# Row sums of the edge-count matrix on another engine, and two smaller moves ahead of them

## The chip, the cores and the metric

The kernel runs on one core of a Trainium2 chip. The metric is the device time of one execution in microseconds; the median of the runs counts. PE is TensorE, DVE VectorE, ACT ScalarE, POOL GpSimd and SP SyncE.

## What is computed

Four graph layers on 6250 nodes of 128 features and 100000 edges (src, dst), each followed by a residual and a layer norm. The change concerns the second layer, and in it the degree `d_v` alone:

```python
# hyperedges: he_idx = dst (2500 of them have a weight), node_idx = src
d_v = segment_sum(hyperedge_weight[he_idx], node_idx, num_segments=num_nodes)
d_v = clip(d_v, 1.0, None);  d_v_inv_sqrt = d_v ** (-0.5)
x_prime = x * d_v_inv_sqrt[:, None]
he_feat = segment_sum(x_prime[node_idx], he_idx, num_segments=num_he) * (hyperedge_weight / d_e)[:, None]
out = segment_sum(he_feat[he_idx], node_idx, num_segments=num_nodes) * d_v_inv_sqrt[:, None]
return out @ W.T + b
```

An edge whose dst is 2500 or more counts with the weight of the last hyperedge, since a gather past the end takes the last one.

## The kernel before

The nodes lie in 49 blocks of 128 (`NB`). Each edge is one row of a tile of 128 edges. The program is a row of phases with a barrier of all engines behind each; within a phase every engine has its own list of instructions, and semaphores alone set the order between them. Five phases matter here.

- **prepare** (L112) loads the edges, builds a bf16 histogram of dst on PE from one-hots that DVE makes, and computes per edge the high and low part of src (`m.shi`, `m.slo`; src = 128 shi + slo) and `m.himask`, 1 where dst is 2500 or more (L269).
- **starts** (L683) computes where each bucket begins.
- **bucket** (`bucket_edges`, L724) sorts the edges by block of src: POOL scatters 784 tiles with an indirect DMA each (L777), for which ACT writes the places and the edge's three columns (weight, dst, src) into the row. Beside it DVE ranks two more parts of the edges (`rank_columns`), and then makes one-hots for a second histogram, `m.chi`: the number of edges of each node with dst of 2500 or more. Per half turn of eight tiles DVE compares the high parts (L796), multiplies by `himask` (L799) and writes eight one-hots of 128x128 of the low part (L801), all in f32; PE multiplies them into one bank of PSUM (L814). SP fetches the edge attributes for the next scatters, and at the end waits until every scatter has landed (L748).
- **lists** (`bucket_lists`, L990): SP loads the three columns of all sorted edges, 832 tiles of 128 rows of 12 bytes, into `m.meta` in four DMAs (L1006). DVE's first seven instructions (L1014 to L1023) don't need them; L1027 and what follows do.
- **build** (`build_counts`, L1070) makes the matrix of edge counts, 49 blocks of 128 src x 2560 dst, one block after the other. For each block the bounds of its lists of tiles are read into registers (`lists`, L1091, on DVE and on PE). Then, tile by tile, DVE writes two one-hots (L1181 of the source, 128x128, L1183 of the destination, 128x512 or 128x1024) into one of two buffers, and PE multiplies them into one or two of five banks of PSUM (L1154). When a part of the block is closed, ACT copies its banks into a row buffer in SBUF (L1124), one of two (`rows[e]`), and SP stores the whole row block to HBM (L1102). From the same row buffer POOL multiplies with the hyperedge weights, `product = rows[e] * m.hwrow` (L1114, 128x2560), and one block later ACT sums the product along its rows into column b of `m.dv` (L1130, an Identity with `accum_out`). At the end DVE adds the part of `m.chi`, takes the maximum with 1 (L1188, L1189), ACT the root and DVE the reciprocal.

The counts that set this order: ACT may copy into a row buffer when its store has landed and the product that read it has been made (`stored`, `multiplied`); POOL may multiply when all five banks are copied (`emptied`) and the sum before has been taken (`weighed`). DVE's list holds nothing of this: it waits for PE's use of the one-hot buffers (`used`) alone.

Of the kernel before, what the change touches and what calls it, by code (L numbers as in the profile page):

```python
# [111 lines left out]
def prepare(nc, m, a):  # L112
# [8 lines left out]
    with phase(nc, "prepare", "filled loaded_edges loaded_rows counted loaded_x loaded_w iota dve hw_row consts nat transposed evacuated "  # L121
# [64 lines left out]
        def _(v):  # L186
# [12 lines left out]
            step(V.memset(m.zerof[:, :], 0.0))  # L199
# [69 lines left out]
            step(V.tensor_scalar(m.himask, m.dst2, float(M), None, ALU.is_ge))  # L269
# [454 lines left out]
def bucket_edges(nc, m, a):  # L724
# [3 lines left out]
    lo = m.gather[:, 0:U * P].rearrange("p (t n) -> p t n", n=P)  # L728
    hi = m.cumhi
    with phase(nc, "bucket", f"attr*{NQ} meta*{NQ} idx_ready scattered*{NQ} ranked ready used_half weighed dve started") as (S, block):  # L730
# [3 lines left out]
        def _(sp):  # L734
# [12 lines left out]
            for q in range(NQ):  # L747
                sp.wait_ge(S["scattered"][q], NI * 16 * QT)  # L748

# [35 lines left out]
        def _(v):  # L785
# [4 lines left out]
            with v.Fori(0, NI) as i:  # L790
                for h in range(2):
# [3 lines left out]
                    hh = hi[:, h * HALF:(h + 1) * HALF, :]  # L795
                    V.tensor_tensor(hh, m.shi[:, cols].unsqueeze(2).to_broadcast([P, HALF, NB]),  # L796
                                    m.iota[:, 0:NB].unsqueeze(1).to_broadcast([P, HALF, NB]), ALU.is_equal).then_inc(S["weighed"], 1)
                    v.wait_ge(S["weighed"], i * 2 + h + 1)
                    V.tensor_tensor(hh, hh, m.himask[:, cols].unsqueeze(2).to_broadcast([P, HALF, NB]), ALU.mult).then_inc(S["ready"], 1)  # L799
                    for k in range(HALF):  # L800
                        V.tensor_scalar(lo[:, h * HALF + k, :], m.iota[:, :], m.slo[:, bass.ds(i * U + h * HALF + k, 1)],  # L801
                                        None, ALU.is_equal).then_inc(S["ready"], 1)
# [5 lines left out]
        def _(pe):  # L808
            nc.tensor.matmul(m.ps[:, 7, 0:NB], m.zerof[:, :], m.zerof[:, 0:NB], start=True, stop=False).then_inc(S["started"], 1)
            with pe.Fori(0, NI) as i:  # L810
                for h in range(2):
                    for k in range(HALF):
                        pe.wait_ge(S["ready"], i * 2 * (HALF + 1) + h * (HALF + 1) + k + 2)
                        last = nc.tensor.matmul(m.ps[:, 7, 0:NB], lo[:, h * HALF + k, :], hi[:, h * HALF + k, :],  # L814
# [3 lines left out]
            nc.tensor.matmul(m.ps[:, 7, 0:NB], m.zerof[:, :], m.zerof[:, 0:NB], start=False, stop=True).then_inc(S["used_half"], 1)  # L818
# [171 lines left out]
def bucket_lists(nc, m, a):  # L990
# [10 lines left out]
    with phase(nc, "lists", "meta dve cmp marked counted taken listed rows") as (S, block):  # L1001
        @block.sync
        def _(sp):
            for k in range(META):
                t0, n = k * (BT // META), BT // META
                sp.dma_start(m.meta[:, t0:t0 + n, :],  # L1006
                             a.bucketed[t0 * P:(t0 + n) * P, DE:DE + 3].rearrange("(t p) d -> p t d", p=P)).then_inc(S["meta"], 16)
            sp.wait_ge(S["meta"], 16 * META)

        @block.vector  # L1010
        def _(v):
# [12 lines left out]
            v.wait_ge(S["meta"], 16 * META)  # L1024
# [45 lines left out]
def build_counts(nc, m, a):  # L1070
# [9 lines left out]
    with phase(nc, "build", "iota dve ready used summed emptied stored*2 multiplied weighed degree root") as (S, block):  # L1080
# [26 lines left out]
        @block.gpsimd  # L1107
        def _(pool):
            nc.gpsimd.iota(iotaI, pattern=[[1, WB]], base=0, channel_multiplier=0).then_inc(S["iota"], 1)

            def body(b, e, u):
                hold(pool, S["emptied"], b * NK + 2 * NK)
                hold(pool, S["weighed"], b + 2)
                nc.gpsimd.tensor_tensor(product, rows[e], m.hwrow[:, :], ALU.mult).then_inc(S["multiplied"], 1)  # L1114
            walk(pool, body)

        @block.scalar
        def _(act):
            def body(b, e, u):
                act.wait_ge(S["stored"][e], u * 16 + 16)  # L1120
                act.wait_ge(S["multiplied"], b + 1)
# [3 lines left out]
                if not isinstance(b, int):  # L1125
                    add(b - 1)

            def add(b):
                act.wait_ge(S["multiplied"], b + 3)
# [631 lines left out]
```

## Time and profile before

| | us |
|---|---|
| median of 3 runs | 7166.35 (7164.99 to 7174.1) |
| the profiled execution | 7181.12 |
| its span | 7179.3 |
| busy in the span: PE, DVE, ACT, POOL | 4074.1, 3560.4, 1242.4, 3799.4 |
| bucket: first and last scatter issued | 475.0, 1526.3 |
| build: first one-hot, degree taken up | 1650.70, 2743.76 |

The rows further down are of three kinds. A row of a group names the line, the engine, the operation, output and input with their sizes, the count, then busy us and the mean ns of one, then the idle time ahead of them and what ended it. A row in order of time begins with its start and its length in us; the bracket at its end is the time for which the engine had been idle, and who ended it ("issue" is time in which it waited for nothing that the profile shows). A row of a stretch gives the busy time of each engine in it with the count of instructions, the granted clock of TensorE as a share of 2.4 GHz, the share of the DMA engines and GB/s. `TENSOR_LOAD` on DVEq is a load of registers by DVE's sequencer.

### The profile page before, as it was taken

How to read it: one execution, taken by the hardware profiler on the slowest of the kernel's cores; microseconds unless marked ns; L12 is line 12 of the kernel's file. 1: busy time of each engine (PE TensorE's matmuls, PEld its weight loads, DVE VectorE, ACT ScalarE, POOL GpSimd, SP SyncE). 2: the span in 40 equal slices, each digit the busy share in tenths (PEclk: the TensorE clock that was granted, in tenths of full speed). 3: DMA queues.
4: the chain of work that ended last, by engine and by line, in shares of the span. 5: the costliest groups of instructions: out<-in, count | busy, mean ns of one | idle time of the engine just before them, and what ended most of it. 6: DMA issues, size and time to landing. Idle time of an engine off the chain costs nothing. (4 is left out here: it accounts for less than half of the span.)

```text
span 7179.3 us, 100051 instructions
## 1 busy us (share of the span) xinstructions
PE 4074.1 (57%) x16921; PEld 2603.6 (36%) x16950; DVE 3560.4 (50%) x11628; ACT 1242.4 (17%) x3951; POOL 3799.4 (53%) x3662
## 2 busy tenths in 40 slices
PE   0700990004555557858668566646666646878785
PEld 0400990001111113434333343423443325777773
DVE  4967770006667763131330212144444456888886
ACT  0000000001222221000020000010000015666663
POOL 0027777731222226747500677747777735777771
PEclk9999999996666768969779555555555558999996
DMA  8411111171111116747347111111111114444442
GB/s 137 66 37 46 49 50 53 53 32 44 58 59 61 55 61 211 259 140 259 131 141 261 45 52 53 52 45 52 52 52 53 52 40 115 129 129 129 129 128 37
DMA packets 674751, 647.60 MB, mean 90 GB/s; under 512 B 495848, under 2 KB 564441, under 8 KB 655638
## 3 DMA queue, kind: packets, MB, share of 16 engines
q1 hardware_dynamic: 546182, 379.55, 19.4%
q0 software_dynamic: 128384, 266.34, 13.2%
q10 hardware_dynamic: 144, 1.28, 0.1%
q14 instruction: 29, 0.24, 0.0%
q8 instruction: 12, 0.20, 0.0%
HBM read 502.61 MB, written 144.27 MB: 90 GB/s over the span
## 5 line engine op out<-in xcount | busy, mean ns | idle before, releaser
L777 POOL DMA_INDIRECT bucketed_edges<-edge_rows,idx x784 | 813.5, 1038 | 705.3 <-issue 673.3
L1321 POOL DMA_INDIRECT gathered<-node_table_xq,idx x832 | 801.2, 963 | 375.1 <-issue 235.9
L359 POOL DMA_INDIRECT gathered<-node_table,idx x816 | 773.9, 948 | 300.6 <-issue 196.6
L374 PE MATMUL ps<-onehots,gathered 128*128 128x128 f32 x1632 | 642.3, 500 | 440.8 <-DMA gathered<-node_table,idx 438.7
L1154 PE MATMUL ps<-onehots 128*128 128x512 bf16 x1152 | 471.0, 491 | 434.5 <-DVE onehots L1183 432.7
L1114 POOL TENSOR_TENSOR gathered<-gathered,side_rows 128x2560 f32<-128x2560 f32 x49 | 273.8, 5587 | 819.6 <-ACT gathered L1130 802.0
L616 POOL DMA_INDIRECT gathered<-node_table,idx x588 | 556.1, 946 | 215.2 <-issue 137.5
L478 POOL DMA_INDIRECT gathered<-node_table,idx x576 | 545.0, 946 | 219.5 <-issue 161.0
L428 PE MATMUL ps<-gathered,junk 128*128 128x512 f32 x1182 | 586.7, 604 | 129.1 <-DMA gathered<-edge_counts 128.9
L374 PEld LDWEIGHTS ps<-onehots,gathered 128*128 128x128 f32 x1632 | 407.3, 311 | 675.7 <-DMA gathered<-node_table,idx 675.4
L631 PE MATMUL ps<-onehots,gathered 128*128 128x128 f32 x1176 | 467.6, 501 | 293.9 <-DMA gathered<-node_table,idx 293.8
L1183 DVE TENSOR_SCALAR onehots<-junk,side_rows 128x1024 bf16<-128x1024 f16 (+1 forms) x722 | 498.4, 690 | 7.2 <-issue 0.4
L389 DVE TENSOR_SCALAR onehots<-iota,off_t,ew_t 128x128 f32<-128x128 f32 x832 | 246.8, 371 | 476.9 <-PE ps L374 475.6
L814 PE MATMUL ps<-gathered 128*128 128x49 f32 x1568 | 334.7, 413 | 252.2 <-DVE gathered L801 252.2
L631 PEld LDWEIGHTS ps<-onehots,gathered 128*128 128x128 f32 x1176 | 294.3, 311 | 467.2 <-DMA gathered<-node_table,idx 467.2
L1181 DVE TENSOR_SCALAR onehots<-iota_b,side_rows,bF 128x128 bf16<-128x128 bf16 x722 | 290.6, 403 | 316.8 <-issue 169.1
L814 PEld LDWEIGHTS ps<-gathered 128*128 128x128 f32 x1568 | 334.6, 333 | 252.4 <-DVE gathered L801 252.4
L529 DVE TENSOR_TENSOR onehots<-ps,off_t 128x512 f32<-128x512 f32 x152 | 104.6, 691 | 594.5 <-PE ps L494 584.8
L1410 PE MATMUL ps<-Wh,eT 128*128 128x128 f32 x1664 | 371.0, 308 | 49.1 <-issue 47.3
L1154 PEld LDWEIGHTS ps<-onehots 128*128 128x128 bf16 x1152 | 84.4, 103 | 817.6 <-DVE onehots L1183 816.8
L647 DVE TENSOR_TENSOR onehots<-ps,off_members 128x512 f32<-128x512 f32 x150 | 103.6, 692 | 525.0 <-PE ps L631 525.0
L1411 PE MATMUL ps<-side_rows,ohT 128*128 x1664 | 358.6, 301 | 0.0
(368 smaller groups left out, 7141.6 us busy)
## 6 DMA issues: line engine op xcount, KB each, us to landing
gathered<-edge_counts SPq DMA_DIRECT2D x99, 1280.0 KB
edge_counts<-gathered SPq DMA_DIRECT2D x49, 1280.0 KB
gathered<-node_table,idx POOLq DMA_INDIRECT x1980
bucketed_edges<-edge_rows SPq DMA_DIRECT2D x52, 544.0 KB, 11.0
edge_rows<-bucketed_edges SPq DMA_DIRECT2D x208, 128.0 KB
gathered<-edge_counts SPq DMA_DIRECT2D x48, 512.0 KB
side_rows<-edge_counts SPq DMA_DIRECT2D x48, 512.0 KB
edge_rows<-in_edge_attr_dram SPq DMA_DIRECT2D x108, 128.0 KB
```

Of the source, the lines that this page charges most:

```text
L359: nc.gpsimd.indirect_dma_start(g[:, k, :], None, table, bass.IndirectOffsetOnAxis(m.idx[:, k:k + 1], 0)).then_inc(S["landed"][k], 16)
L374: last = nc.tensor.matmul(m.ps[:, q, e * P:(e + 1) * P], g[:, k, :], m.oh[:, k, :], start=True, stop=True)
L428: mm = nc.tensor.matmul(m.ps[:, k, :], m.junk[:, j, :], row_piece(m, j, k), start=first, stop=False)
L478: nc.gpsimd.indirect_dma_start(g[:, k, :], None, a.table, bass.IndirectOffsetOnAxis(m.idx[:, k:k + 1], 0)).then_inc(S["landed"][k], 16)
L616: nc.gpsimd.indirect_dma_start(g[:, k, :], None, a.table, bass.IndirectOffsetOnAxis(m.idx[:, k:k + 1], 0)).then_inc(S["landed"][k], 16)
L631: last = nc.tensor.matmul(m.ps[:, q, 0:P], g[:, k, :], m.oh[:, k, :], start=e == 0, stop=e == G - 1)
L777: nc.gpsimd.indirect_dma_start(a.bucketed, bass.IndirectOffsetOnAxis(m.idx[:, k:k + 1], 0), m.erow[:, k, :], None).then_inc(S["scattered"] ...
L814: last = nc.tensor.matmul(m.ps[:, 7, 0:NB], lo[:, h * HALF + k, :], hi[:, h * HALF + k, :], start=False, stop=False)
L1154: last = T.matmul(m.ps[:, k, :], ohs[h], ohd[h][:, (k - k0) * KB:(k - k0 + 1) * KB], start=False, stop=False)
L1183: V.tensor_scalar(ohd[h][:, 0:w], iotaK[:, 0:w], m.meta[:, bass.ds(t + h, 1), 1], -float(k0 * KB), ALU.subtract, ALU.is_equal).then_inc(S[ ...
L1321: nc.gpsimd.indirect_dma_start(g[:, k, :], None, a.table2, bass.IndirectOffsetOnAxis(m.idx[:, k:k + 1], 0)).then_inc(S["landed"][s], 16)
L1410: T.matmul(out, m.eT[:, 2 * h + e // 2, :], m.Wh[:, e % 2, :], start=True, stop=False)
```

## The change

Three things are changed.

In **build** POOL's product and ACT's sum go. DVE does both in one instruction, `scalar_tensor_tensor` with `accum_out`, for the block before, at the end of its own list for each block: behind the last one-hots of block b, ahead of the register load of block b+1. ACT's copies wait for this weighing (`weighed`) in place of the product.

In **bucket** the second histogram is made in bf16 and without the product by the mask: `prepare` computes `m.shigh`, the high part of src where dst is 2500 or more and some 30000 above it elsewhere, so that the comparison alone leaves those edges out. The fill of an f32 zero tile goes.

The load of the **edge columns** goes from the start of lists to the end of SP's list in bucket, behind its wait for all scatters.

```diff
+++ prepare
-            step(V.memset(m.zerof[:, :], 0.0))
...
-            step(V.tensor_scalar(m.himask, m.dst2, float(M), None, ALU.is_ge))
+            step(V.tensor_scalar(m.shigh, m.dst2, float(M), PAD, ALU.is_lt, ALU.mult))
+            step(V.tensor_tensor(m.shigh, m.shigh, m.shi, ALU.add))
+++ bucket, SP
             for q in range(NQ):
                 sp.wait_ge(S["scattered"][q], NI * 16 * QT)
+            for k in range(META):
+                b0, n = k * (BT // META), BT // META
+                sp.dma_start(m.meta[:, b0:b0 + n, :],
+                             a.bucketed[b0 * P:(b0 + n) * P, DE:DE + 3].rearrange("(t p) d -> p t d", p=P)).then_inc(S["loaded"], 16)
+            sp.wait_ge(S["loaded"], 16 * META)
+++ bucket, DVE
-                    hh = hi[:, h * HALF:(h + 1) * HALF, :]
-                    V.tensor_tensor(hh, m.shi[:, cols].unsqueeze(2).to_broadcast([P, HALF, NB]),
-                                    m.iota[:, 0:NB].unsqueeze(1).to_broadcast([P, HALF, NB]), ALU.is_equal).then_inc(S["weighed"], 1)
-                    v.wait_ge(S["weighed"], i * 2 + h + 1)
-                    V.tensor_tensor(hh, hh, m.himask[:, cols].unsqueeze(2).to_broadcast([P, HALF, NB]), ALU.mult).then_inc(S["ready"], 1)
+                    V.tensor_tensor(m.ohhi[:, h * HALF:(h + 1) * HALF, :],
+                                    m.shigh[:, cols].unsqueeze(2).to_broadcast([P, HALF, NB]),
+                                    m.iota[:, 0:NB].unsqueeze(1).to_broadcast([P, HALF, NB]), ALU.is_equal).then_inc(S["ready"], 1)
                     for k in range(HALF):
-                        V.tensor_scalar(lo[:, h * HALF + k, :], m.iota[:, :], m.slo[:, bass.ds(i * U + h * HALF + k, 1)],
+                        V.tensor_scalar(m.ohlo[:, h * HALF + k, :], m.iotab[:, :], m.slo[:, bass.ds(i * U + h * HALF + k, 1)],
                                         None, ALU.is_equal).then_inc(S["ready"], 1)
+++ lists
-        @block.sync
-        def _(sp):
-            for k in range(META):
...
-            v.wait_ge(S["meta"], 16 * META)
+++ build, POOL
-            def body(b, e, u):
-                hold(pool, S["emptied"], b * NK + 2 * NK)
-                hold(pool, S["weighed"], b + 2)
-                nc.gpsimd.tensor_tensor(product, rows[e], m.hwrow[:, :], ALU.mult).then_inc(S["multiplied"], 1)
-            walk(pool, body)
+++ build, ACT
-                act.wait_ge(S["multiplied"], b + 1)
+                act.wait_ge(S["weighed"], b + 1)
...
-            def add(b):
-                act.wait_ge(S["multiplied"], b + 3)
-                nc.scalar.activation(product, product, ACT.Identity, accum_out=m.dv[:, bass.ds(b, 1)]).then_inc(S["weighed"], 1)
+++ build, DVE, behind the one-hots of block b
+                if not isinstance(b, int):
+                    weigh(b - 1, 1 - e)
+
+            def weigh(b, e):
+                v.wait_ge(S["weighed"], b + 2)
+                v.wait_ge(S["emptied"], b * NK + 2 * NK)
+                V.scalar_tensor_tensor(product, rows[e], 1.0, m.hwrow[:, :], ALU.mult, ALU.mult,
+                                       accum_out=m.dv[:, bass.ds(b, 1)]).then_inc(S["weighed"], 1)
             walk(v, body)
+            weigh(NB - 1, (NB - 1) % 2)
```

On DVE, from the last one-hots of one block of the build to the first of the next (`ISA` is register arithmetic or a wait, `start_i` holds the bounds of the lists). Before:

```order
L1183 TENSOR_SCALAR onehots<-junk,side_rows 128x1024
L1176 REGISTER_ALU
L1176 COMPARE_AND_BRANCH
L1091 ISA
L1091 TENSOR_LOAD start_i
L1096 ISA x2
L1176 UNCONDITIONAL_BRANCH
L1176 ISA
L1181 ISA x2
L1181 TENSOR_SCALAR onehots<-iota_b,side_rows,bF 128x128
```

The register load follows the one-hots directly. The same place after the change:

```order
L1162 TENSOR_SCALAR onehots<-junk,side_rows 128x1024
L1155 REGISTER_ALU
L1155 COMPARE_AND_BRANCH
L1170 ISA
L1171 ISA
L1172 ISA
L1172 SCALAR_TENSOR_TENSOR gathered,dv<-gathered,side_rows 128x2560
L1084 ISA
L1084 TENSOR_LOAD start_i
L1089 ISA x2
L1155 UNCONDITIONAL_BRANCH
L1155 ISA
```

The weighing and three register instructions stand between the one-hots and the register load. On SP, from its last fetch of edge attributes in bucket to the first store of the build; L78 is the end of a phase with its barrier. Before:

```order
L743 COMPARE_AND_BRANCH
L78 UNCONDITIONAL_BRANCH
L1002 UNCONDITIONAL_BRANCH
L1006 DMA side_rows<-bucketed_edges 128x208x3 x4
L78 UNCONDITIONAL_BRANCH
L1098 UNCONDITIONAL_BRANCH
L1102 DMA edge_counts<-gathered 128x2560
```

The four loads stand behind the barrier that ends bucket. After:

```order
L741 COMPARE_AND_BRANCH
L750 DMA side_rows<-bucketed_edges 128x208x3 x4
L78 UNCONDITIONAL_BRANCH
L1091 UNCONDITIONAL_BRANCH
L1095 DMA edge_counts<-gathered 128x2560
```

The loads stand ahead of that barrier, and SP has no part in lists.

## Rows read from the trace of the kernel before

**Rows 1.** Page part 5, the costliest groups (columns: see the section above).

```profile
L1114 POOL TENSOR_TENSOR gathered<-gathered,side_rows 128x2560 f32<-128x2560 f32 x49 | 273.8, 5587 | 819.6 <-ACT gathered L1130 802.0
```

**Rows 2.** Table of stretches: busy PE, PEld, DVE, ACT, POOL; clock, DMA share, GB/s.

```profile
185.00:360.00 175.00, 133.76 (x785) 81.56 (x785) 174.31 (x882) 0.00 (x0) 0.00 (x0) 1.00 0.39 62
...
1060.00:1528.00 468.00, 0.00 (x0) 0.00 (x0) 0.02 (x1) 18.58 (x132) 355.65 (x367) 1.00 0.20 52
1651.00:2732.00 1081.00, 553.68 (x1617) 126.74 (x1641) 758.41 (x1444) 242.26 (x337) 268.19 (x48) 0.69 0.14 58
```

**Rows 3.** Order of time in one row block (start us, length us, engine, line).

```profile
2019.53 24.50 SPq L1102 DMA_DIRECT2D edge_counts<-gathered  x2
2020.67 0.31 DVE L1181 TENSOR_SCALAR onehots<-iota_b,side_rows,bF 128x128 bf16<-128x128 bf16 x1 [3.18 <-issue]
...
2020.91 0.35 DVE L1183 TENSOR_SCALAR onehots<-junk,side_rows 128x512 bf16<-128x512 f16 x1
...
2021.73 5.76 DVE L1183 TENSOR_SCALAR onehots<-junk,side_rows 128x512 bf16<-128x512 f16 x1
2021.77 5.57 POOL L1114 TENSOR_TENSOR gathered<-gathered,side_rows 128x2560 f32<-128x2560 f32 x1 [14.71 <-ACT gathered L1130]
2027.41 0.30 DVE L1181 TENSOR_SCALAR onehots<-iota_b,side_rows,bF 128x128 bf16<-128x128 bf16 x1
...
2029.62 0.31 DVE L1181 TENSOR_SCALAR onehots<-iota_b,side_rows,bF 128x128 bf16<-128x128 bf16 x1 [0.40 <-issue]
```

**Rows 4.** Groups by form, 1647 to 2745 us.

```profile
L1181 DVE TENSOR_SCALAR onehots<-iota_b,side_rows,bF 128x128 bf16<-128x128 bf16 x722 | 290.6, 403 | 316.8 <-issue 169.1 <-PE ps L1154 127.4
L1183 DVE TENSOR_SCALAR onehots<-junk,side_rows 128x512 bf16<-128x512 f16 x292 | 289.4, 991 | 0.8
```

**Rows 5.** Order of time, first one-hot of blocks 0 and 1.

```profile
1650.70 0.32 DVE L1181 TENSOR_SCALAR onehots<-iota_b,side_rows,bF 128x128 bf16<-128x128 bf16 x1 [1.98 <-issue]
...
1666.40 4.75 DVE L1181 TENSOR_SCALAR onehots<-iota_b,side_rows,bF 128x128 bf16<-128x128 bf16 x1 [2.89 <-issue]
```

**Rows 6.** Stretches of line 1183 alone, DVE busy, clock, DMA: block 0.

```profile
1650.00:1664.00 14.00, 6.00 (x14) 0.67 0.00 0
```

**Rows 7.** Order of time, DVE, first one-hots of two more blocks.

```profile
2044.45 0.31 DVE L1181 TENSOR_SCALAR onehots<-iota_b,side_rows,bF 128x128 bf16<-128x128 bf16 x1 [2.79 <-issue]
...
2088.57 0.31 DVE L1181 TENSOR_SCALAR onehots<-iota_b,side_rows,bF 128x128 bf16<-128x128 bf16 x1 [1.58 <-PE ps L1154]
```

**Rows 8.** Line 1091 between 2041 and 2046 us (ns min/median/max, start us).

```profile
L1091 DVEq TENSOR_LOAD <-start_i x1: 2085/2085/2085, 2041.5 to 2041.5; - x1
```

**Rows 9.** Groups by form of DVE, whole span.

```profile
L1506 DVE SCALAR_TENSOR_TENSOR hid<-hid,biases 128x128 f32<-128x128 f32 x832 | 192.8, 286 | 0.0
...
L289 DVE TENSOR_SCALAR gathered<-iota_b,gathered 128x128 bf16<-128x128 bf16 x784 | 136.0, 249 | 0.0
...
L1506 DVE DVE_READ_ACCUMULATOR hid<-hid,biases 128x1 f32 x832 | 67.6, 81 | 0.0
...
L1647 DVE TENSOR_TENSOR t_nodes<-t_nodes,bF 128x2560 f32<-128x2560 f32 x1 | 2.8, 2826 | 0.0
...
L261 DVE TENSOR_TENSOR dst_t<-dst_t,tabs 128x784 f32<-128x784 f32 x1 | 1.0, 976 | 0.0
```

**Rows 10.** Order of time at the end of the build.

```profile
2743.76 0.27 DVE L1188 SCALAR_TENSOR_TENSOR dv<-chi,side_rows,dv 128x49 f32<-128x49 f32 x1 [12.34 <-ACT gathered L1130]
```

**Rows 11.** Stretches of line 777 alone: POOL busy, clock, DMA share, GB/s.

```profile
524.00:722.00 198.00, 156.83 (x136) 1.00 0.17 46
722.00:1060.00 338.00, 262.40 (x249) 1.00 0.19 50
```

**Rows 12.** Order of time between the two stages.

```profile
1526.33 0.97 POOL L777 DMA_INDIRECT bucketed_edges<-edge_rows,idx  x1 [0.31 <-issue]
...
1532.77 0.65 DVE L1014 TENSOR_SCALAR tabs<-tile_iota_i,endp 49x832 f32<-49x832 f32 x1 [472.75 <-PEq L81]
...
1598.95 0.71 DVE L1027 TENSOR_SCALAR gathered<-side_rows 128x832 f32<-128x832 f32 x1 [57.97 <-DMA side_rows<-bucketed_edges]
```

More of the change, by code:

```diff
@@ L727, in bucket_edges @@
     NQ, QT = 4, U // 4
-    lo = m.gather[:, 0:U * P].rearrange("p (t n) -> p t n", n=P)
-    hi = m.cumhi
-    with phase(nc, "bucket", f"attr*{NQ} meta*{NQ} idx_ready scattered*{NQ} ranked ready used_half weighed dve started") as (S, block):
+    with phase(nc, "bucket", f"attr*{NQ} meta*{NQ} idx_ready scattered*{NQ} ranked ready used_half loaded dve started") as (S, block):
         rows = bass.AP(tensor=a.attr.tensor, offset=0, ap=[[NT * DE, P], [DE, NT], [1, DE]])
@@ L808, in _ @@
         def _(pe):
-            nc.tensor.matmul(m.ps[:, 7, 0:NB], m.zerof[:, :], m.zerof[:, 0:NB], start=True, stop=False).then_inc(S["started"], 1)
+            nc.tensor.matmul(m.ps[:, 7, 0:NB], m.zerob[:, :], m.zerob[:, 0:NB], start=True, stop=False).then_inc(S["started"], 1)
             with pe.Fori(0, NI) as i:
@@ L813, in _ @@
                         pe.wait_ge(S["ready"], i * 2 * (HALF + 1) + h * (HALF + 1) + k + 2)
-                        last = nc.tensor.matmul(m.ps[:, 7, 0:NB], lo[:, h * HALF + k, :], hi[:, h * HALF + k, :],
+                        last = nc.tensor.matmul(m.ps[:, 7, 0:NB], m.ohlo[:, h * HALF + k, :], m.ohhi[:, h * HALF + k, :],
                                                 start=False, stop=False)
                     last.then_inc(S["used_half"], 1)
-            nc.tensor.matmul(m.ps[:, 7, 0:NB], m.zerof[:, :], m.zerof[:, 0:NB], start=False, stop=True).then_inc(S["used_half"], 1)
+            nc.tensor.matmul(m.ps[:, 7, 0:NB], m.zerob[:, :], m.zerob[:, 0:NB], start=False, stop=True).then_inc(S["used_half"], 1)
 UB = 7
@@ L1000, in bucket_lists @@
     halves = lambda t: t.rearrange("p (h t) -> p h t", h=2)
-    with phase(nc, "lists", "meta dve cmp marked counted taken listed rows") as (S, block):
-        @block.sync
-        def _(sp):
-            for k in range(META):
[L1005 to L1008, printed above, removed]
+    with phase(nc, "lists", "dve cmp marked counted taken listed rows") as (S, block):
         @block.vector
@@ L1079, in build_counts @@
     zeros = m.zerob[:, 0:1].to_broadcast([P, KB])
-    with phase(nc, "build", "iota dve ready used summed emptied stored*2 multiplied weighed degree root") as (S, block):
+    with phase(nc, "build", "iota dve ready used summed emptied stored*2 weighed degree root") as (S, block):
         def walk(eng, body):
@@ L1124, in body @@
                     nc.scalar.copy(rows[e][:, k * KB:(k + 1) * KB], m.ps[:, k, :]).then_inc(S["emptied"], 1)
-                if not isinstance(b, int):
-                    add(b - 1)
-            def add(b):
-                act.wait_ge(S["multiplied"], b + 3)
-                nc.scalar.activation(product, product, ACT.Identity, accum_out=m.dv[:, bass.ds(b, 1)]).then_inc(S["weighed"], 1)
             walk(act, body)
-            add(NB - 1)
             act.wait_ge(S["degree"], 1)
@@ L1163, in _ @@
             v.sem_inc(S["weighed"], 2)
-            v.sem_inc(S["multiplied"], 2)
             v.sem_inc(S["stored"][0], 16)
@@ L1545, in gnn_kernel @@
         m.srcm = up[:, 0:BT + U3]
-        m.cumhi = up[:, 0:U * NB].rearrange("p (t b) -> p t b", b=NB)
         low = m.gather[:, 0:U * D].bitcast(BF16)
@@ L1553, in gnn_kernel @@
         m.off, m.start, m.rank = sb("off_t", [P, BT + U]), sb("start_t", [P, BT]), sb("rank_t", [P, NT])
-        m.shi, m.slo, m.himask = m.start[:, 0:NT], m.off[:, 0:NT], m.ew[:, 0:NT]
+        m.shi, m.slo, m.shigh = m.start[:, 0:NT], m.off[:, 0:NT], m.ew[:, 0:NT]
         m.tabs = sb("tabs", [P, BT])
@@ L1570, in gnn_kernel @@
         m.ident, m.identb, m.tri, m.ones = sb("ident", [P, P]), sb("ident_b", [P, P], BF16), sb("tri", [P, P]), sb("ones", [P, P])
-        m.zerob, m.zerof = sb("zero_b", [P, P], BF16), sb("zero_f", [P, P])
+        m.zerob = sb("zero_b", [P, P], BF16)
         m.w1, m.w2, m.W = sb("w1", [P, D]), sb("w2", [P, D]), sb("W", [P, D])
```

## The prediction, made blind

> **What bounds the kernel now.** I read the page's costliest groups first, then a table by stage, then the order of time inside one row block of the build, since an average over the span hides which wait ends last. The change touches two stages: the scatter of the edges ("bucket") and the build of the edge-count matrix. In the build POOL works 5.6 us in each of 49 row blocks and looks idle otherwise [rows 1], DVE is the busiest engine, and its busy time is where the story is [rows 2].
>
> In one block of the build DVE writes the one-hots and PE multiplies them. At 2021.73 a one-hot of 128x512, elsewhere 0.35 us, lasts 5.76 us. POOL's product of the previous count row runs from 2021.77 to 2027.34; the one-hot ends at 2027.49 [rows 3]. So DVE isn't working there, it is shut out as long as POOL's product lasts. The groups by form give the sum: 292 narrow one-hots average 991 ns against 0.35 us for an undisturbed one, which is 187.2 us too much; 722 of the source form average 403 ns against 0.31, which is 66.8 us [rows 3, 4]. Together **254.0 us** of standstill in 48 blocks, 5.3 us each. (The 49th product comes after the last one-hot.) DVE is on the path here: the next pair of one-hots starts as soon as the shut-out one ends, and PE has nothing to multiply meanwhile.
>
> Block 0 is the control: nothing has been copied out yet, so POOL doesn't run. It writes 14 one-hot pairs from 1650.70 to 1663.51, **0.915 us** each, and then DVE idles 2.89 us until block 1 at 1666.40 [rows 5, 6]. The idle time between blocks is mostly one register load, here of 2.09 us, for the block's list bounds and the register arithmetic behind it [rows 8]; it comes in a pattern of four: 3.18, 2.79, 3.18, 1.58, mean **2.68** [rows 3, 7].
>
> The bucket stage ends with POOL's scatters, not with the histogram: DVE has nothing left from 1060 us on, and POOL scatters until 1527 [rows 2].
>
> **The build, term by term.** Before, from the first one-hot (1650.70) to the end of the last (2731.42) are 1080.7 us, then 12.3 us of idling until DVE takes up the degree at 2743.76 [rows 5, 10]: 1093.1 in all. Without 48 gaps of 2.68 (128.6) and without the standstill, 722 pairs take 698.1 us, 0.967 each.
>
> *Removed:* POOL's 49 products and ACT's 49 sums, so the 254.0 us of standstill. I also take block 0's 0.915 us a pair in place of 0.967: after each standstill PE starts empty and DVE, with two buffers, waits for it. The granted clock doesn't explain the difference: it is 0.67 in block 0 and 0.69 on the mean of the stage [rows 2, 6], so most of either is a mix of the 1.2 and the 2.4 GHz level. That makes 722 x 0.915 = 660.6 us.
>
> *Added:* one DVE instruction a block, 128x2560 f32 from two operands in SBUF, with a sum. The same size without a sum took 2826 ns; the nearest with a sum, at 128x128, took 286 ns and 81 ns for reading the sum out [rows 9]. From 286 at 128 to 2826 at 2560 elements is 1.044 ns an element, so the sum costs nothing in the stream: 2.83 + 0.08 = 2.91 us. It waits for two counts. The one of the previous block's copies was reached some 14 us earlier (that block's last part is copied as the next block begins), the one of the previous weighing as well. So nothing new is waited for; what is queued behind it on DVE is the next block's register load and first one-hots, for which PE waits.
>
> *Hidden or not:* the weighing stands ahead of the register load. DVE's sequencer goes on while an instruction runs. The one-hot behind the 5.76 us one starts without a gap, though elsewhere the loop's turn shows 0.40 us of "issue" there [rows 3]; and the register load of 2041.5 [rows 8] begins 0.2 us ahead of the end of the last one-hot of its block, the next block's first one-hot starting 2.79 us after that end [rows 7]. So load and arithmetic should run under the weighing. The gap becomes the longer of the two: weighing 0.25 + 2.91 = 3.2 us, or register work, the old gap plus about 0.45 us for three more register instructions and the dispatch. With the four gaps: 3.6, 3.2, 3.6, 3.2, mean **3.4**. 47 gaps of 3.4 and the first of 2.89 are 162.7 us. If nothing overlaps, the gap is 2.68 + 0.45 + 2.91 = 6.0; the bounds are 3.2 and 6.0, and I take 3.4 because the rows show the overlap.
>
> *Tail:* instead of copies, ACT's sum, POOL's product and ACT's sum again (12.3 us) there are two weighings behind each other, 0.25 + 2 x 2.91, about 6.3 us.
>
> After: 660.6 + 162.7 + 6.3 = 829.6. Against 1093.1 that is **-263.5 us**. The row store keeps its cover: two blocks for landing before, some 34 us after.
>
> **The other edits.** *Histogram.* Per half DVE loses one of two products of 128x392, and one-hots and matmul go to bf16. The same loop in bf16 stands in the first stage and took 175 us without POOL [rows 2], so it should end near 900 instead of 1060. That is off the path; what counts is what it does to the scatters. They come every 1.275 us alone, 1.357 beside the f32 histogram, 1.456 beside the ranking [rows 2, 11]. Before: 249 x 0.082 = 20.4 us lost. After, 177 us at 1.357: 130 scatters, 10.6 us lost. **-10 us**; at the ranking's rate +2, with no disturbance -20.
>
> *Edge columns.* SP issues the four loads right behind the wait for all scatters, so "beside" is no longer than the phase boundary: 1527.3 (end of the last scatter) to 1532.77 (DVE's first work in the next phase). The load itself is 66.2 us up to DVE's first use at 1598.95 [rows 12]. But DVE's work of 1532.77 to 1540.98, which lay under the load, now follows it: +8.2 us. Against it the load leaves up to 5.4 us earlier, less landing and the boundary that now stands behind the load (2.5 to 3). **+6**, between +3 and +10.
>
> *First stage:* one DVE product of 128x784 more, 0.98 us [rows 9], one small fill less: +1.
>
> Sum: -263.5 - 10 + 6 + 1 = -266.5. The profiled execution took 7181.1 us (span 7179.3), 0.2% over the median of 7166.35; its difference carried to the median gives 7166.35 - 266.5 = **6900 us**.
>
> **Rivals.** *PE, not the restart, sets 0.967.* Then the work keeps 698.1: +37, 6937. Block 0 speaks against it, but it is one block of 49.
>
> *The register load waits for the weighing.* Gap 6.0: 47 x 2.6 = +124, 7024. For it: no row shows a load under so long an instruction.
>
> *The sum takes a second clock per element.* Then the weighing lasts 0.15 + 2 x 2.67 + 0.08 = 5.6 us, the gap 5.8: +114 and +5 in the tail, 7019. Against it stands the 286 ns of the instruction with a sum at 128x128, two operands in SBUF, which would have been about 0.42 us [rows 9]. The Trainium skill, Vector Engine (DVE) Microarchitecture Reference, § Points that are easy to get wrong, says that this kind of instruction runs at half rate with two SBUF sources that aren't bf16. By that rule 7019; the trace's row disagrees with it.
>
> *The bf16 one-hots stop the scatters.* They follow each other more closely than the f32 ones. If POOL stood still during all 784 (136.0 us [rows 9]), the stage would lose 136 instead of 10.6: 7026. The rows speak against it: beside the f32 one-hots a scatter lost 6%. The Trainium skill, SBUF — State Buffer, § SBUF: two separate sides, says that DVE in its two-port modes locks the port pair that GpSimd needs for writing descriptors, and that the loser waits for the whole instruction. In the build the trace agrees, 5.76 us beside 5.57; for the scatters by that rule 7026.
>
> *Slower: POOL isn't what stops DVE.* The row store is issued at 2019.53, just ahead of the standstill [rows 3]. If its traffic shut DVE out, the standstill stays and the weighings come on top: +34 in the gaps, -6 tail, -3 elsewhere: 7191. It decides as soon as less than about 25 us of the 254.0 go. Against it: the ends agree with POOL's within 0.15 us.
>
> **How the numbers follow.** Forecast 6900: 0.74. Work at 0.967: 0.09. Load waits: 0.06. Second clock: 0.04. Scatters stopped: 0.03. Slower: 0.02. Better than 6860, with PE at 2.4 GHz throughout: 0.02. The low end adds 0.90 us a pair (-11), gaps of 3.2 (-9), undisturbed scatters (-10) and +3 at the columns (-3), and a little for PE's clock: 6860. The high end takes in 0.967 (+37), scatters at the ranking's rate (+12), columns at +10 (+4) and a quarter of the gap's upper bound (+30): 6985. What stays out is the three cases near 7020 and the slower one, 0.15. Measurement tells 0.2% (14 us) from no change. Faster 0.97, same 0.01, slower 0.02.
>
> **What would show it.** Right: no one-hot over 1 us in the build, their means at 0.31 and 0.35 us; weighings of 2.83 us; gaps between blocks near 3.4; the build near 830 us. Wrong: gaps near 6 (load or second clock, told apart by the weighing's own length); one-hots still of 5 us; scatters over 1.46 us apart beside the histogram; the first use of the columns over 10 us later after the last scatter.

## The result: 2.7% faster, about three quarters of the forecast gain

The changed kernel takes 6971.31 us (median of 8 runs, 6968.0 to 6975.41) against 7165.67 us before (8 runs): a ratio of 0.9729 [0.9718, 0.9739], 194 us less. A second timing of the same two kernels (e12 below) gave 0.9714 [0.9700, 0.9729], 204 us less. The forecast was 266 us less.

The profiled execution took 6951.39 us, span 6949.6 us; that is 20 us under the median of the first timing and 5 under the second (6956.87). The comparison by stage goes from span to span: 7179.3 to 6949.6, **-229.7 us**.

**The build.** This is the table of stretches of the kernel after (us; busy PE, PEld, DVE, ACT, POOL with counts; clock, DMA share, GB/s). The stretches are the histogram beside the scatters, the scatters alone, and the build:

```profile
725.00:900.00 175.00, 123.94 (x784) 80.21 (x784) 174.74 (x882) 5.49 (x39) 143.30 (x105) 1.00 0.15 41
900.00:1533.00 633.00, 0.23 (x2) 0.10 (x1) 0.21 (x1) 25.75 (x183) 480.19 (x502) 1.00 0.20 53
1659.00:2524.00 865.00, 559.62 (x1617) 127.04 (x1642) 652.14 (x1547) 134.16 (x246) 0.90 (x1) 0.76 0.18 74
```

The build's stretch was 1081 us long in [rows 2]; DVE is now busy for 652 us in it instead of 758, although it has taken over the weighings, and POOL does nothing after its iota. The groups by form of DVE in that stretch (busy us, mean ns, idle before and its releasers) say why:

```profile
L1160 DVE TENSOR_SCALAR onehots<-iota_b,side_rows,bF 128x128 bf16<-128x128 bf16 x722 | 227.1, 315 | 208.2 <-issue 95.2 <-PE ps L1134 85.1
L1162 DVE TENSOR_SCALAR onehots<-junk,side_rows 128x1024 bf16<-128x1024 f16 x430 | 209.1, 486 | 0.6
L1172 DVE SCALAR_TENSOR_TENSOR gathered<-gathered,side_rows 128x2560 f32<-128x2560 f32 x49 | 138.5, 2826 | 2.2
L1162 DVE TENSOR_SCALAR onehots<-junk,side_rows 128x512 bf16<-128x512 f16 x292 | 103.0, 353 | 0.8
```

The source one-hots average 315 ns where [rows 4] had 403, the narrow ones 353 where they had 991: the whole standstill of 254.0 us is gone. ACT's sum, which went with the product, wasn't its cause: in the trace of the kernel before, 189 one-hots ran beside such a sum and no product, and none lasted over 0.36 us, while all 48 stretched ones ended within 0.15 us of a product. A weighing lasts 2.826 us with its sum, as long as the product without a sum in [rows 9]. Two gaps between blocks, in order of time (start us, length us, idle before):

```profile
2007.93 0.49 DVE L1162 TENSOR_SCALAR onehots<-junk,side_rows 128x1024 bf16<-128x1024 f16 x1
2008.45 2.83 DVE L1172 SCALAR_TENSOR_TENSOR gathered<-gathered,side_rows 128x2560 f32<-128x2560 f32 x1
2011.20 0.08 DVE L1172 DVE_READ_ACCUMULATOR gathered<-gathered,side_rows  x1
2011.20 0.31 DVE L1160 TENSOR_SCALAR onehots<-iota_b,side_rows,bF 128x128 bf16<-128x128 bf16 x1
...
2024.24 0.49 DVE L1162 TENSOR_SCALAR onehots<-junk,side_rows 128x1024 bf16<-128x1024 f16 x1
2024.78 2.83 DVE L1172 SCALAR_TENSOR_TENSOR gathered<-gathered,side_rows 128x2560 f32<-128x2560 f32 x1
2027.54 0.08 DVE L1172 DVE_READ_ACCUMULATOR gathered<-gathered,side_rows  x1
2028.33 0.32 DVE L1160 TENSOR_SCALAR onehots<-iota_b,side_rows,bF 128x128 bf16<-128x128 bf16 x1 [0.71 <-issue]
```

The two register loads that fall into these gaps, one row (ns min/median/max, first and last start us):

```profile
L1084 DVEq TENSOR_LOAD <-start_i x2: 868/1472/2075, 2008.8 to 2025.4; - x2
```

In the first gap the load is a short one of 0.87 us, done under the weighing, and the next one-hot follows the weighing at once. In the second it takes 2.08 us, as in [rows 8], from 2025.4 to 2027.4: it too lies under the weighing, and only 0.71 us of register work behind it look out. One load in four is short, the other three take 2.08 us. Over the four kinds of gap the means are 3.6, 3.3, 3.6 and 2.8 us, 159.6 us in all 48. What stayed long are the pairs themselves: 694.4 us for 722, **0.962 us each**.

**The other stages.** The scatters beside the histogram, in order of time on POOL, come one per 1.78 us, each 1.47 us long where [rows 12] had 0.97:

```profile
785.73 1.48 POOL L781 DMA_INDIRECT bucketed_edges<-edge_rows,idx  x1 [0.30 <-issue]
787.51 1.47 POOL L781 DMA_INDIRECT bucketed_edges<-edge_rows,idx  x1 [0.30 <-issue]
789.29 1.47 POOL L781 DMA_INDIRECT bucketed_edges<-edge_rows,idx  x1 [0.30 <-issue]
```

And the boundary behind the last scatter, in order of time (it answers to [rows 12]):

```profile
1533.28 0.96 POOL L781 DMA_INDIRECT bucketed_edges<-edge_rows,idx  x1 [0.30 <-issue]
1535.57 15.54 SPq L750 DMA_DIRECT2D side_rows<-bucketed_edges  x2
...
1602.71 0.64 DVE L1008 TENSOR_SCALAR tabs<-tile_iota_i,endp 49x832 f32<-49x832 f32 x1 [702.23 <-PEq L81]
...
1610.95 0.71 DVE L1020 TENSOR_SCALAR gathered<-side_rows 128x832 f32<-128x832 f32 x1
```

The span's 229.7 us, term by term (us; "trace" is the profile of after against that of before):

| term | forecast | trace | how the trace's number is made |
|---|---|---|---|
| standstill | -254.0 | -254.0 | no one-hot over 1 us |
| 722 pairs | 660.6 | 694.4 | pairs of all blocks, gaps left out |
| 48 gaps | 162.7 | 159.6 | sum |
| tail | 6.3 | 5.8 | last one-hot's end to the degree |
| **build** | **-263.5** | **-233.4** | 859.7 against 1093.1 |
| histogram | -10 | +5.8 | last scatter +6.95, less 1.15 from prepare |
| columns | +6 | +5.05 | last scatter to first use: 77.67 against 72.62 |
| prepare | +1 | +1.15 | phase length |
| the rest | 0 | -8.3 | attend (a phase of a later layer) -3.2, nothing else over 1.2 |

So two terms are left to explain: 34 us in the pairs, and 16 us with the wrong sign in the histogram.

### The profile page after: what moved, and what is told of

Same layout as the page of the kernel before. It is cut to its first block and busy times, and to the rows that moved or that the text cites. A ratio compares the mean times of both kernels' runs of the same rounds, so it can differ in the third digit from the quotient of the medians.

```text
span 6949.6 us, 97939 instructions
## 1 busy us (share of the span) xinstructions
PE 3872.8 (56%) x16135; PEld 2351.7 (34%) x16164; DVE 3361.2 (48%) x11628; ACT 1127.5 (16%) x3853; POOL 3523.5 (51%) x3613
## 5 line engine op out<-in xcount | busy, mean ns | idle before, releaser
L374 PE MATMUL ps<-onehots,gathered 128*128 128x128 f32 x1632 | 642.8, 500 | 439.1 <-DMA gathered<-node_table,idx 435.2
L374 PEld LDWEIGHTS ps<-onehots,gathered 128*128 128x128 f32 x1632 | 407.8, 312 | 674.0 <-DMA gathered<-node_table,idx 673.9
L631 PE MATMUL ps<-onehots,gathered 128*128 128x128 f32 x1176 | 467.4, 501 | 292.8 <-DMA gathered<-node_table,idx 292.8
L631 PEld LDWEIGHTS ps<-onehots,gathered 128*128 128x128 f32 x1176 | 294.5, 311 | 465.7 <-DMA gathered<-node_table,idx 465.7
L494 PEld LDWEIGHTS ps<-onehots,gathered 128*128 128x128 f32 x1152 | 215.3, 201 | 380.1 <-issue 190.1
L1160 DVE TENSOR_SCALAR onehots<-iota_b,side_rows,bF 128x128 bf16<-128x128 bf16 x722 | 227.1, 315 | 208.2 <-issue 95.2
L1162 DVE TENSOR_SCALAR onehots<-junk,side_rows 128x1024 bf16<-128x1024 f16 (+1 forms) x722 | 312.1, 432 | 1.4
L494 PE MATMUL ps<-onehots,gathered 128*128 128x128 f32 x1152 | 251.3, 304 | 101.4 <-DMA gathered<-node_table,idx 99.9
```

Source lines behind the costliest of these rows:

```text
L374: last = nc.tensor.matmul(m.ps[:, q, e * P:(e + 1) * P], g[:, k, :], m.oh[:, k, :], start=True, stop=True)
L494: last = nc.tensor.matmul(sums[q % NS], g[:, k, :], m.oh[:, k, :], start=e == 0, stop=e == G - 1)
L631: last = nc.tensor.matmul(m.ps[:, q, 0:P], g[:, k, :], m.oh[:, k, :], start=e == 0, stop=e == G - 1)
```

## The experiments

All ratios are against the kernel before, timed beside it on the same chip. e1 to e12 are the runs 1 to 12. For scale, 0.001 is 7.2 us.

**1. The weighing alone.** The kernel before, with the build of the kernel after; histogram and columns as before.

> The kernel before with the row sums alone moved to DVE; histogram and edge columns as before. Theory (POOL's product shuts DVE out): no one-hot of the build over 1 us, pairs at 0.963 us as in the changed kernel, build about 866 us in place of 1099, and -233 us: about 6933. If the histogram and the columns are what is missing from the forecast, this kernel is faster than the changed one (6971). Rival (the row store shuts DVE out): one-hots of 5 us stay, and the time is at 7166 or above.

Measured: 6986.1 us, ratio 0.9774 [0.9754, 0.9794]. The build does what it does in the kernel after (871 us against 866; pairs of 0.968 us), yet the kernel gained less than expected. Stage by stage, a single place far from the change is longer: attend, whose code is the same, takes 1130.1 us instead of 1083.7. What DVE waited for in attend, first in the kernel after, then here (us in total, times, longest):

```profile
DVE hid L1473 <- PE ps L1400: 101.2, 106, 11.5
DVE mnew L1430 <- PE ps L1389: 37.9, 104, 0.5
```

```profile
DVE mnew L1437 <- issue: 86.7, 24, 4.0
DVE hid L1480 <- PE ps L1407: 67.4, 69, 11.5
```

24 times, once a turn of the attend loop, DVE stands some 3.5 us with nothing to wait for, at the jump back to the loop's head. The page's list of DMA queues names the work: the queue that carries instructions moved 29 packets in the kernels before and after, and 149 here. The first fence is the kernel after, the second this one (packets, MB, share):

```profile
q14 instruction: 29, 0.24, 0.0%
```

```profile
q14 instruction: 149, 1.22, 0.1%
```

120 more packets are 5 for each of the 24 jumps. Between 5810 and 6800 us, inside the loop, that queue moves 115 packets here and none in the kernel after. So code of the loop is fetched anew each turn. What differs is the place of the loop in DVE's program: row 1234 here, counted from the program's start, against 1225 before and 1228 after; run 7 tests this. The Trainium skill (Runtime: NRT & Kernel Launch, § Instruction fetch mechanics) says that a taken branch to code that is outside the two blocks held at the time waits for a DMA that fetches it; packets and stalls agree. The ratio stands for 162 us; without the 46 us of attend the weighing alone is worth about 208. (Run 11 times the same weighing with a longer stall; there the like sum, 182 us and 65.5 of attend, gives 247. In both traces the build is some 228 us shorter.)

**2. The bf16 histogram alone.**

> The kernel before with the bf16 histogram alone. Theory (bf16 one-hots in a tight row let one scatter through per half turn): scatters 1.7 to 1.78 us apart beside the histogram, some 43 us lost there in place of 22, and +15 to +35 us: 7180 to 7200. Rival (the prediction: a shorter histogram disturbs for a shorter time): scatters at 1.36 us, -10 us: 7156.

Measured: 7186.1 us, ratio 1.0039 [1.0025, 1.0052]: slower by 28 us. Beside the histogram 99 scatters come at a median of 1.777 us; [rows 11] had 249 in 338 us. My -10 is refuted.

**3. The columns alone.**

> The kernel before with the load of the edge columns alone moved to SP's list in the scatter stage. Theory (the load hides nothing there, and DVE's first work of the next phase comes out from under it): +5 us, 7171, DVE's first use of the columns 77 us after the last scatter was issued in place of 72.6. Rival (the load runs beside the scatters or the boundary): 0 to -5 us.

Measured: ratio 1.0007 [0.9997, 1.0016]. That is +5 us and can't be told from nothing by the time. In its trace the first use of the columns comes 77.7 us after the last scatter in place of 72.6: the 5 us of the table again.

**4. The kernel after with a fixed column** in the source one-hots, so that no register picks the block's number (that number is left out of the comparison).

```
-  V.tensor_scalar(ohs[h], m.iotab[:, :], m.meta[:, bass.ds(t + h, 1), 2], m.bF[:, bass.ds(b, 1)],
+  V.tensor_scalar(ohs[h], m.iotab[:, :], m.meta[:, bass.ds(t + h, 1), 2], m.bF[:, 0:1],
```

> The changed kernel, with the one-hot of the source compared against the column of block 0 in every block: the block's own number is left out of the comparison, so the counts are not those of the reference. Theory (block 0 was fast because its block number is a constant, so a register instruction per one-hot falls away): pairs at 0.915 us in all blocks, about -35 us against the changed kernel: 6936. Rival (PE's restart behind each gap sets the pair): pairs stay at 0.963, 6971.

Measured: 6914.95 us, ratio 0.9666 [0.9653, 0.9679], 0.0063 or 45 us under the kernel after (34 us by the second timing of that kernel). In the trace the build is 43.9 us shorter: pairs of **0.907 us** in place of 0.962, 39.2 us together, and 4.7 us in the gaps. The clock isn't it (0.75 in the pairs' stretch of after, 0.76 here). The group of the source one-hots in its build:

```profile
L1160 DVE TENSOR_SCALAR onehots<-iota_b,side_rows,bF 128x128 bf16<-128x128 bf16 x722 | 227.1, 314 | 170.5 <-issue 105.3 <-PE ps L1134 41.7
```

The instruction takes the same 314 ns; the idle time before it fell from 208.2 to 170.5. That line's own rows show what went: the register instructions that DVE's sequencer works off ahead of it, first in the kernel after, then here (ns min/median/max):

```profile
L1160 DVEq FUSED_REGOPS  x1430: 75/173/208, 1662.4 to 2515.6; - x179
...
L1160 DVEq ALU_OP  x7: 40/40/45, 1663.3 to 1674.4; - x7
```

```profile
L1160 DVEq FUSED_REGOPS  x722: 173/173/208, 1669.5 to 2478.8; - x181
...
L1160 DVEq ALU_OP  x361: 40/40/52, 1670.4 to 2479.0; - x181
```

Two register instructions per one-hot became one and at times a short one. The 7 short ones of the kernel after lie between 1663.3 and 1674.4, that is in block 0: there the block's number is a constant of the program. The profile books the saved time as waiting for PE (85.1 to 41.7 us) and not as issue: in the trace's records the first register instruction of the line carries the wait for PE's release, and the second one follows it.

**5. No row sums.** The kernel after without the weighings, `dv` set to one.

> Left out: the row sums, which are set to one, with the 49 weighings of 2.83 us; all else is the kernel after (6971 us). Theory: in the kernel after, most of a weighing lies beside the register load at the head of the next block, which takes its time anyway: the one gap of the kernel after that has no weighing (behind block 0) is 2.90 us, against 3.40 in the mean. Then 47 gaps fall by 0.5 us and the last weighing of 2.9 us goes: 26 us less, 6945 us. Rival: the weighing stands on the path in full, 48 x 2.9 = 139 us less, 6832 us.

Measured: 6917.36 us, ratio 0.9650 [0.9637, 0.9664]. In the build, 26 us less (839.8 against 865.7), as the theory has it: the gaps' sum falls from 159.6 to 131.5 us, so 139 us of weighings cost 28 us in the gaps. The other rival's 139 us are refuted. From span to span this kernel is 40 us shorter than the kernel after (by the ratios 57 and 46 us under its two timings). The rest of the 40 is in the bucket stage, which is 16.6 us shorter though nothing was changed there: in this execution the scatters fell into step late (1.49 us apart in the mean, median 1.31).

**6. The histogram's one-hots from a PSUM copy of the iota,** still bf16, the eight one-hots of a half turn in one instruction (the expectation's sixteen are those of a full turn).

```
-  for k in range(HALF):
-      V.tensor_scalar(m.ohlo[:, h * HALF + k, :], m.iotab[:, :], m.slo[:, bass.ds(i * U + h * HALF + k, 1)], None, ALU.is_equal)
+  V.tensor_tensor(m.ohlo[:, h * HALF:(h + 1) * HALF, :], m.ps[:, 6, 0:P].unsqueeze(1).to_broadcast([P, HALF, P]),
+                  m.slo[:, cols].unsqueeze(2).to_broadcast([P, HALF, P]), ALU.is_equal)
```

> The kernel after (6971 us), with the histogram's one-hots made from a PSUM copy of the iota, 16 at once in one instruction with two tensor operands, still in bf16. Theory: it is the short bf16 one-hots (0.25 us each, in SBUF alone) that hold a scatter until the half turn's last and set one scatter per 1.778 us; without them the scatters keep the 1.26 us that they have alone, however long the histogram takes: 104 scatters x (1.68 - 1.26) = 43 us less, 6928 us. Rival: any DVE work beside the scatters costs them the same, so that spacing stays at 1.36 (as beside the histogram of before) or more: 33 us less at best, or none, 6938 to 6971 us.

Measured: 7014.58 us, ratio 0.9784 [0.9771, 0.9797]: *slower* than the kernel after. But the step aimed at went as the theory has it. POOL in the histogram's stretch, in order of time, and the table of that stretch for the scatters' line:

```profile
785.88 0.96 POOL L781 DMA_INDIRECT bucketed_edges<-edge_rows,idx  x1 [0.30 <-issue]
787.14 0.97 POOL L781 DMA_INDIRECT bucketed_edges<-edge_rows,idx  x1 [0.30 <-DMA edge_rows<-in_edge_attr_dram]
788.41 0.95 POOL L781 DMA_INDIRECT bucketed_edges<-edge_rows,idx  x1 [0.30 <-issue]
```

```profile
725.00:883.00 158.00, 119.72 (x125) 1.00 0.20 54
```

A scatter takes 0.96 us again, they are 1.263 us apart beside the histogram as alone, and the bucket stage is 44.0 us shorter. All of that and more goes in attend, which is 100.5 us longer: the loop now stands in row 1201, and the instruction queue moves 149 packets. By the theory it would have been 6928 us; the time alone would have spoken against it.

**7. The kernel before, shifted.** Nine idle memsets of one column ahead of the attend loop on DVE, nothing else.

> The kernel before with nine idle memsets of one column ahead of the attend loop on DVE, which puts the loop where it stands in the kernel with the weighing alone (row 1234 of DVE's program, against 1225 before and 1228 after). Theory: the 3.4 us that DVE stands at each of 24 jumps back to that loop's head in the weighing-alone kernel come from where the loop stands in the program, not from the weighing: the jumps cost 3.4 us here too, the attend phase is 47 us longer, and the kernel takes about 50 us more than before, 7215 us. Rival: the stall has to do with the build's own change, or came by chance: 1 us more for the memsets, 7167 us.

Measured: 7254.26 us, ratio 1.0115 [1.0099, 1.0130]. What DVE waited for in attend:

```profile
DVE mnew L1443 <- issue: 96.7, 24, 4.5
DVE hid L1486 <- PE ps L1411: 84.1, 80, 10.4
```

Attend is 80.8 us longer than before, and the instruction queue moves 150 packets. So the place alone makes the stall, also with the build of before; its size was larger than the 47 us that I had taken from e1.

**8. Both mends.** As e6, and the source one-hots read their block's number from a fixed column: two columns in turn, each lowered by 256 ahead of a weighing.

```
+  V.tensor_scalar(m.bF[:, e:e + 1], m.bF[:, e:e + 1], -2.0 * P, None, ALU.add).then_inc(S["moved"], 1)
   V.scalar_tensor_tensor(product, rows[e], 1.0, m.hwrow[:, :], ALU.mult, ALU.mult,
```

> The kernel of the PSUM histogram, with the block's number for the source one-hots in a fixed column (two columns in turn, each lowered by 256 by DVE ahead of every weighing) in place of a column picked by a register. Theory: the pair of one-hots falls from 0.962 to the 0.907 us of the kernel with the fixed column (722 x 0.055 = 40 us less), the lowering adds some 0.1 to 0.2 us to each of 47 gaps (7 us); with the 43 us of the histogram: 6971 - 40 + 7 - 43 = 6895 us. Rival: each lowering and its wait hold up the next register load, so that the gap grows by as much as the pairs gain: 6928 us.

Measured: 6981.98 us, ratio 0.9734 [0.9720, 0.9749]. The build is 33.8 us shorter than after's (pairs 0.916 us, gaps 158.9 us, so the lowering cost nothing there), the bucket stage 44.3 us. Attend is 99.9 us longer: the loop stands in row 1199, and here DVE stands twice a turn:

```profile
DVE mnew L1434 <- issue: 80.4, 24, 3.6
...
DVE mnew L1436 <- issue: 55.6, 24, 4.1
```

**9. The same, placed.** 24 idle memsets ahead of the loop, which put it in row 1223.

> The kernel with both mends (6982 us), with 24 idle memsets of one column ahead of the attend loop on DVE, so that the loop's head stands in row 1223 of DVE's program and not in row 1199; in the kernels that had no stall at the jump back it stood in rows 1219 to 1228. Theory: the stall of 3.3 us at each of 24 jumps goes, attend falls from 1180 to 1081 us, and the kernel takes 6982 - 99 = 6883 us, plus up to 3 us for the memsets. Rival: the stall belongs to what the mends do and stays: 6985 us.

Measured: **6874.71 us** (6874.28 to 6878.53), ratio **0.9588** [0.9575, 0.9601], 107 us less than e8. The stall is gone from attend's waits and the queue is back at 29 packets; attend takes 1081.3 us:

```profile
DVE hid L1479 <- PE ps L1404: 104.2, 107, 8.5
DVE mnew L1436 <- PE ps L1393: 37.8, 104, 0.4
```

This version beats both kernels, the one after by 90 to 100 us (0.0126 to 0.0141 of ratio), for the same computation.

**10. The same with the columns loaded in the lists phase.**

> The same with the edge columns loaded in the lists phase again, as before, and not behind the scatters. Theory: the columns' load behind the last scatter costs 5 us of path there, as in the run of the columns alone (78.0 us from the last scatter to the first use, against 73): 5 us less than the placed kernel, 6878 us. Rival: no difference that can be measured, 6883 us.

Measured: 6874.77 us, ratio 0.9588 [0.9575, 0.9601]: no difference. In its trace the first use of the columns comes 73.0 us after the last scatter, against 77.7 in e9's, but bucket and lists together take only 2.8 us less, which is within what two executions differ by. So the 5 us of the columns are in every trace (77.7 in eight with the load behind the scatters, 72.6 to 73.0 in six without) and in no timing.

**11. The weighing alone, shifted** by 26 idle memsets to row 1260.

> The kernel with the weighing alone (ratio 0.9774), with 26 idle memsets ahead of the attend loop on DVE, which puts the loop's head in row 1260 and not in row 1234. Theory: a place's stall comes back at a regular distance (rows 1199 and 1201 and row 1234 stall, 1219 to 1228 don't), so that row 1260 is free of it: attend falls from 1130 to 1083 us, ratio 0.971, 6955 us, and the weighing alone is then worth 217 us. Rival: every row behind 1228 stalls, and the ratio stays at 0.977 or rises to 0.984 with a stall of the size of the shifted kernel's.

Measured: 6989.65 us, ratio 0.9746 [0.9733, 0.9759], with 150 packets and attend at 1149.3 us, where 1083 and 6955 us were expected. My guess that the free places come back after some 32 rows falls. Rows 1219 to 1228 are free of the stall; 1199, 1201, 1234 and 1260 aren't. Which rule sets this stays open, the more so as it isn't shown that a row of the program's listing is one slot of the code in memory.

**12. The kernel after once more,** for a second trace.

> The kernel after once more, unchanged, for a second trace: its first profiled execution (6951 us) is 20 us below the median of its timed runs (6971 us). Theory: executions differ in how soon the scatters fall into step with the histogram's half turns (104 scatters in that stretch in the first trace, spaced 1.68 us in the mean; 99 at 1.76 us in the runs of the histogram alone and of the fixed column): a trace near 6971 us shows some 99 scatters at 1.76 us and a bucket phase some 8 us longer, which is 8 of the 20 us. Rival: the 20 us lie in another phase (the ranking stretch, the build, attend), with the scatters as in the first trace.

Measured: 6956.87 us (6953.78 to 6965.47), ratio 0.9714 [0.9700, 0.9729]. The trace shows the 99 scatters at 1.75 us in the mean and a bucket stage 4.4 us longer where 8 were expected. But this execution took 6954 us and not some 6971: falling into step sooner accounts for some 4 of the 20 us. Where the first timing's 20 us lay stays open; no trace of it shows them.

## Why the forecast was right in direction and 60 to 70 us too good

**Right.** *POOL's product is what shuts DVE out.* All 254.0 us of standstill went with it, and the row store, the cause in the slower rival, is still there. *The sum costs nothing in the stream*: the weighing lasts 2.826 us, and the rival of 7019 falls. By the Trainium skill (Vector Engine (DVE) Microarchitecture Reference, § Points that are easy to get wrong) it should run at half rate, with two f32 operands in SBUF, by an estimate of mine 5.6 us. The measurement differs, and it decides. *The register load is hidden under the weighing*: gaps of 3.6, 3.3, 3.6, 2.8 us against the forecast 3.6, 3.2, 3.6, 3.2 (the floor of 3.2 for a weighing was 0.4 us too high), and e5 prices the weighings at 28 us in the gaps instead of 139. *The tail* (5.8 against 6.3), *the columns* (+5.05 against +6, in the trace) and *prepare* held.

**Wrong, first: "I also take block 0's 0.915 us a pair in place of 0.967."** The reason given, that PE starts empty after a standstill, isn't what sets the pair: with all standstills gone it is 0.962. Block 0 was no control. It differs from the others in the absence of POOL, but also in its code: its number is a constant, so each source one-hot needs one register instruction less. e4 takes just this away in all blocks and gets 0.907 us; e8 and e9 get 0.916 and 0.915 with the right number in a fixed column. And its 14 pairs are few: with the same code of the build block 0 took 0.904 us a pair in the kernel after and 0.976 in e6. The term was 722 x (0.962 - 0.915) = 34 us too small. The rival "the work keeps 0.967" had the right number, and a wrong reason (PE). I had the row that tells: the line's register instructions are listed apart on the sequencer, and I looked at the engine's rows alone. In the trace of the kernel before, the 7 short ones lie in block 0 as well:

```profile
L1181 DVEq FUSED_REGOPS  x1430: 75/173/208, 1650.4 to 2730.5; - x179
...
L1181 DVEq ALU_OP  x7: 40/40/45, 1651.3 to 1662.6; - x7
```

**Wrong, second: "After, 177 us at 1.357: 130 scatters, 10.6 us lost. -10 us."** I carried the rate beside the f32 one-hots over to the bf16 ones. It was 1.680 us in the first trace, so 104 x (1.680 - 1.2625) = 43.4 us are lost, against 243 x (1.364 - 1.275) = 21.6 before: the edit costs +22, and +28 measured alone. The trace shows only +5.8 since the scatters alone and beside the ranking happened to run faster in that execution: 1.2625 for 1.275 and 1.403 for 1.456, worth 6 and 9 us. Executions differ by as much without any edit: the last scatter goes out at 1513.8 to 1526.3 us in the five traces with the f32 histogram, at 1516.6 to 1549.1 in the five with these bf16 one-hots and at 1488.0 to 1489.8 in the four with the one-hots of e6. The means are 1520.1, 1535.4 and 1488.9, so over all traces the edit costs some 15 us. How the two fall into step: a scatter goes out as the last one-hots of a half turn end, and its own end lies 1.39 us into the next half turn of 1.778 us, where one short one-hot lasts 0.42 us instead of 0.25. So it looks as if the scatter's last part were held until that place in the row of one-hots; one scatter per half turn is what gets through. The rival "the bf16 one-hots stop the scatters" was this mechanism with too high a price, 125 us more. By the Trainium skill (SBUF — State Buffer, § SBUF: two separate sides) GpSimd and a DVE instruction in a two-port mode hold a shared pair of ports in turn, each for a whole instruction. The build agrees with that, 5.76 us beside 5.57 [rows 3], and e6, where one operand lies in PSUM, frees the scatters altogether (1.263 us). That the ports are the cause for the scatters is argued from this; e6 also has fewer and longer instructions, and no run tells the two apart.

**Not in the forecast at all: the place of later code.** The change moved the attend loop by three rows on DVE, and happened to leave it in rows without a stall. That was luck: six rows further, as in e1, it would have cost about 46 us, and at e6's place 100.

Against the median the forecast missed by 71 us in the first timing and by 57 in the second. From span to span the miss is 37 us: the two terms carry 34 and 16 of it, and the 8 us of the rest, with some 4 in the gaps and the other small terms, went the other way. The remainder, 34 and 20 us, is the difference between profiled and timed executions: the profiled one of the kernel before lay 15 us over its median, that of the kernel after 20 and 5 us under its medians. Why is open.

## What to carry to other kernels

A part of the run that serves as a control has to run the same instructions as the rest, the sequencer's register instructions included: a first turn peeled off a loop has constants where the others have registers. When DVE work beside POOL's indirect DMAs is made faster, look at what the DMAs get, not at when DVE ends. And before a difference is put down to an edit, look at every stage for a change, and at the packets of the instruction queue: code that is moved by a few instructions can cost a loop far away more than the edit gains.

## What the runs showed that was not expected

- A loop of 326 rows on DVE stands 3.2 to 3.9 us at each jump back (medians), or 0.2, by its place in the program, and in e6 and e8 some 2.3 us more behind the loop's first instructions: attend is 46 to 100 us longer over 24 turns, with 120 more packets on the instruction queue.
- One register instruction (82 to 86 ns) in a short loop of 0.3 to 0.5 us instructions cost 39 us over 722 pairs, and the profile books it as waiting for the other engine.
- A sum in a 128x2560 f32 instruction adds 83 ns for reading it out, and nothing to the stream; a 2.08 us register load of the same engine runs under it.
- Scatters and short bf16 one-hots fall into step: one scatter per half turn of 1.777 us, the median of 99 to 104 in both traces of the kernel after, where alone they come every 1.263 us. Without the weighings (e5) they fell into step late, and the median was 1.31.
